# Three engines' loops over pairs of experts written out, copies of row numbers and masks left out, and one subtraction moved up in the gates' work

## The chip, the cores and the metric

The kernel runs on one core of a Trainium2 chip. Its time is device microseconds (us) from the first to the last instruction on that core. The engines are TensorE (PE; PEld is its weight load), VectorE (DVE), ScalarE (ACT), GpSimd (POOL) and SyncE (SP). SP and POOL issue the DMAs; POOL's are mostly indirect ones, which gather or scatter rows by a list of row numbers.

## The reference

The input is 4096 tokens of 256 float32 values. Three layers follow one another: half a mixture-of-experts layer, an attention over 1024 fixed keys and values, and the same mixture-of-experts layer again.

```python
x = x + 0.5 * _L0_ffn_ref(_layernorm(x), Wg, W_in, W_out)
x = x + _L0_attn_ref(_layernorm(x), key_param_tokens, value_param_tokens)
x = x + 0.5 * _L0_ffn_ref(_layernorm(x), Wg, W_in, W_out)
# _L0_ffn_ref: E, K, F = 8, 2, 512; C = ceil(K * S / E * 1.25) = 1280
probs = softmax(xf @ Wg); top_vals, top_idx = top_k(probs, 2)
loc = rank of each (choice, token) within its expert; keep = loc < C
gates = top_vals * keep, divided by their sum
a, g = split(inp @ W_in[e]);  out_e = (gelu(a) * g) @ W_out[e]
y = sum over the two choices of gate * out_e[row]
```

## The kernel before, in words

An expert has room for 1280 tokens. They are worked on in five chunks of 256 (`CPE` = 5); two experts make a pair of ten chunks (`PAIR` = 10), and four pairs a layer (`NPAIR` = 4). A chunk has four steps (`FT` = 4, one for each 128 of the 512 hidden columns), so a pair has 40 steps. All products are formed from a high and a low part of each operand (three matmuls for one, `PRODUCTS`), so each operand needs a high part (a cast on ACT) and a low part (a subtraction on DVE).

How a chunk runs. POOL gathers its 256 rows of normed tokens, with each token's two gates beside them, into `slots` (`load_slots`, two indirect DMAs of 128 rows). PE turns them (L605) into the bank `TP`; ACT writes the high part of `xT` (L850, `slots_hi`) and DVE the low part (L1105, `slots_lo`). In each step PE forms both halves of the hidden columns (`front`, L623), ACT takes the gelu (L855), DVE multiplies (L1134) and splits the product into `m_ring` (L1136, L1138), and PE forms the second product two steps later (`back`, L636). At the end of a chunk DVE adds the gated result to rows of the running sums (`add_result`, L1155). POOL gathers those rows ahead of it (`load_sums`, L425) and scatters them back behind it (`store_sums`, L434). The first sums of an expert may be gathered only when all of the expert before it are stored (`all_stored_before`).

The engines run on their own and meet at semaphores; each one's order is that of the code. PE's code is written out for all four pairs. On POOL, DVE, ACT and SP the first three pairs are a hardware loop (`Fori`) and the last one is written out behind it. Inside the loops a wait compares a semaphore with a register. POOL's indirect DMAs take their row numbers from `cur_in` and `cur_out`, and DVE its mask from `cur_mask`: two-deep buffers of one expert each, into which POOL copies an expert's columns of `rows_in`, `rows_out` and `choice_mask` (L389, L395, three small copies for each expert). POOL waits for its own copy ahead of the next gather (L458, L459).

The start of a layer. DVE makes the row numbers (`route_rows`), splits half of the first expert's weights (L1084), makes the gates (`gates`, L1088 to L1099) and then the first `slots_lo` (L1105). SP waits for the gates, stores them (L286), issues the next expert's weights (L261, L265), waits until the first four chunks have been gathered (L293) and writes the gates beside the normed tokens (L294). POOL gathers the first four chunks (L401), makes three copies, gathers the gates of these chunks (L417), waits for SP's L294 (`gates_added`), and enters its loop: copy, L409, L425.

## Time and profile before

| | |
|---|---|
| median of 3 runs | 1105.9 us (1101.24 to 1108.8) |
| the profiled execution | 1103.28 us, of which the span is 1101.5 us |
| PE busy | 1020.6 us (93%) |
| DVE busy | 771.9 us (70%) |
| POOL busy | 665.8 us (60%) |
| ACT busy | 413.8 us (38%) |

The first expert layer runs from about 82 to 454 us of the span, the attention from there to about 694 us, and the second expert layer from about 721 us to the end. In both expert layers the granted clock is at its higher level from a few us after the start.

### The profile page before, as it was taken

Reading aid. Unit: us, or ns where it says so; the run is one execution under the profiler, and the core shown is the slowest. Engines: PE = TensorE matmul, PEld = TensorE weight load, DVE = VectorE, ACT = ScalarE, POOL = GpSimd, SP = SyncE. Lnnn points to the kernel's source line nnn. Section 1 sums busy time; section 2 is a strip of 40 time slices with the busy share of each in tenths; the row PEclk is TensorE's granted clock in tenths of the full one; section 3 lists DMA queues with packets and bytes.
Section 4 is the critical chain, followed back from the end, with each engine's and each line's share of the span. In section 5 each row is a group of like instructions: output and inputs, shape, how many; then the busy total and the mean of one; then the engine's idle time right before and its main releaser. Section 6 shows DMA issues by size and latency. Waiting matters only on the chain. (4 is left out here: it accounts for less than half of the span.)

```text
span 1101.5 us, 22318 instructions
## 1 busy us (share of the span) xinstructions
PE 1020.6 (93%) x7922; PEld 990.6 (90%) x7922; DVE 771.9 (70%) x2326; ACT 413.8 (38%) x830; POOL 665.8 (60%) x686
## 2 busy tenths in 40 slices
PE   5859999999999999599999999579999999999996
PEld 4848999999999999588999999479999999999996
DVE  7895877767777687455666655667768787777864
ACT  5623232222322222177777776322222222232221
POOL 5226767777776776444444444177777776777764
PEclk9858999999999999899999999679999999999999
DMA  8645333333333322331100111153343243432220
GB/s 268 203 137 123 115 112 108 114 109 107 107 109 112 97 70 77 125 125 37 41 27 33 40 39 39 58 119 118 116 110 97 90 134 108 118 97 75 59 67 23
DMA packets 73750, 106.42 MB, mean 97 GB/s; under 512 B 21918, under 2 KB 54690, under 8 KB 73584
## 3 DMA queue, kind: packets, MB, share of 16 engines
q0 software_dynamic: 23680, 56.62, 18.3%
q1 hardware_dynamic: 49968, 48.45, 13.9%
q8 instruction: 63, 1.03, 0.4%
q14 instruction: 39, 0.32, 0.1%
HBM read 81.98 MB, written 37.95 MB: 109 GB/s over the span
## 5 line engine op out<-in xcount | busy, mean ns | idle before, releaser
L623 PE MATMUL bank<-xT,w_hl 128*128 128x256 f32 x3840 | 521.2, 286 | 5.0 <-DVE xT L1105 5.0
L623 PEld LDWEIGHTS bank<-xT,w_hl 128*128 128x128 f32 x3840 | 484.9, 193 | 5.8 <-DVE xT L1105 5.8
L855 ACT ACTIVATE act<-bank 128x256 f32<-128x256 f32 x320 | 122.6, 383 | 530.2 <-PE bank L623 530.2
L636 PE MATMUL bank<-w_hl,m_ring 128*128 128x256 f32 x1920 | 283.6, 284 | 4.8 <-DVE m_ring L1138 4.8
L636 PEld LDWEIGHTS bank<-w_hl,m_ring 128*128 128x128 f32 x1920 | 253.0, 192 | 6.7 <-DVE m_ring L1138 6.2
L1134 DVE TENSOR_TENSOR act<-act,bank 128x256 f32<-128x256 f32 x320 | 133.6, 417 | 116.8 <-ACT act L855 110.5
L409 POOL DMA_INDIRECT slots<-normed_tokens,cur_in x144 | 146.7, 1019 | 66.2 <-issue 27.2
L1138 DVE TENSOR_TENSOR m_ring<-act,m_ring 128x256 fp32r<-128x256 f32 x320 | 137.1, 429 | 10.9
L535 POOL TENSOR_TENSOR sqsum<-sqsum,sq 128x512 f32<-128x512 f32 x56 | 74.2, 1325 | 107.7 <-ACT sq L927 107.6
L1136 DVE CAST m_ring<-act 128x256 fp32r<-128x256 f32 x320 | 103.6, 324 | 11.0
L434 POOL DMA_INDIRECT token_sums<-slots,cur_out x80 | 85.4, 1068 | 38.4 <-issue 24.0
L434 POOL DMA_INDIRECT out_x<-slots,cur_out x80 | 85.9, 1073 | 37.5 <-issue 24.1
L425 POOL DMA_INDIRECT slots<-out_x,cur_out x80 | 84.3, 1054 | 37.6 <-issue 23.3
L425 POOL DMA_INDIRECT slots<-token_sums,cur_out x80 | 87.6, 1094 | 31.0 <-issue 24.2
L1272 DVE TENSOR_TENSOR w_hl<-act,w_hl 128x512 fp32r<-128x512 f32 x64 | 44.2, 691 | 88.3 <-ACT w_hl L918 88.2
L1155 DVE SCALAR_TENSOR_TENSOR slots<-bank,slot_gate,slots 128x256 f32<-128x256 f32 x160 | 69.6, 476 | 50.6 <-DMA slots<-token_sums,cur_out 26.7
L729 PEld LDWEIGHTS bank<-val,w_hl 128*128 128x128 f32 x768 | 100.2, 191 | 5.0
L716 PE MATMUL bank<-w_hl,keyT 128*128 128x512 f32 x384 | 102.6, 404 | 0.7 <-ACT w_hl L901 0.7
L729 PE MATMUL bank<-val,w_hl 128*128 128x256 f32 x768 | 101.7, 283 | 0.0
L716 PEld LDWEIGHTS bank<-w_hl,keyT 128*128 128x128 f32 x384 | 69.2, 192 | 13.0 <-ACT w_hl L901 1.1
L605 PE MATMUL bank<-ident,slots 128*128 128x128 f32 x320 | 49.8, 280 | 12.6 <-DMA slots<-normed_tokens,rows_in 6.3
L805 ACT ACTIVATE xn<-x,shift,rstd 128x256 f32<-128x256 f32 x94 | 48.7, 590 | 26.1 <-POOL shift L363 26.1
(136 smaller groups left out, 979.2 us busy)
## 6 DMA issues: line engine op xcount, KB each, us to landing
normed_tokens<-xn SPq DMA_DIRECT2D x16, 516.0 KB, 3.6
w_raw<-in_L_ffn_W_in SPq DMA_DIRECT2D x32, 256.0 KB
w_raw<-in_L_ffn_W_in SPq DMA_DIRECT2D x16, 384.0 KB, 3.0
w_raw<-in_L_ffn_W_out SPq DMA_DIRECT2D x16, 384.0 KB
x<-in_L_attn_inputs SPq DMA_DIRECT2D x8, 512.0 KB, 8.5
out_x<-x SPq DMA_DIRECT2D x8, 512.0 KB, 2.9
x<-token_sums SPq DMA_DIRECT2D x7, 512.0 KB, 7.1
slots<-normed_tokens,cur_in POOLq DMA_INDIRECT x144
```

The source lines that it names most:

```text
L409: nc.gpsimd.indirect_dma_start(out=slot_in[q % IN_BUFS][:, s, :], out_offset=None, in_=xnorm, in_offset=bass.IndirectOffsetOnAxis(ap=cur_i ...
L425: nc.gpsimd.indirect_dma_start(out=sum_rows[q % 2][:, s, :], out_offset=None, in_=sums[layer], in_offset=bass.IndirectOffsetOnAxis(ap=cur_ ...
L434: nc.gpsimd.indirect_dma_start(out=sums[layer], out_offset=bass.IndirectOffsetOnAxis(ap=cur_out[:, q // CPE, n:n + 1], axis=0), in_=sum_ro ...
L535: nc.gpsimd.tensor_tensor(sqsum[:, c % 2, :], sqsum[:, c % 2, :], sq[:, n % 2, :], ALU.add).then_inc(sq_added, 1)
L623: mm = nc.tensor.matmul(bank[s % 4][:, half * SW:(half + 1) * SW], w_in_hl[:, (q // CPE) % 2, a, kt, f0:f0 + P], xT[:, q % 2, c, kt, 0:SW] ...
L636: mm = nc.tensor.matmul(bank[4 + q % 2][:, sl * D:(sl + 1) * D], m_ring[:, s % 4, a, sl * P:(sl + 1) * P], w_out_hl[:, q // CPE, c, ft, :] ...
L716: mm = nc.tensor.matmul(bank[n % 2][:], keyT[:, a, kt, st * P:(st + 1) * P], aT[:, c % 2, b, kt, :], start=(m == 0 and kt == 0), stop=(m = ...
L729: mm = nc.tensor.matmul(bank[2 + 2 * (c % 2) + t // 2][:, (t % 2) * D:(t % 2 + 1) * D], ring[:, n % RING, a, t * P:(t + 1) * P], val[:, b, ...
L855: nc.scalar.activation(m_act[:, s % 4, :], bank[s % 4][:, 0:SW], ACT.Gelu).then_inc(gelu_done, 1)
L1134: nc.vector.tensor_tensor(h, h, bank[s % 4][:, SW:2 * SW], ALU.mult).then_inc(hid_done, 1)
L1136: nc.vector.tensor_copy(m_ring[:, s % 4, HI, :], h).then_inc(hid_hi, 1)
L1138: nc.vector.tensor_tensor(m_ring[:, s % 4, LO, :], h, m_ring[:, s % 4, HI, :].bitcast(F32), ALU.subtract).then_inc(hid_ready, 1)
```

## The change

On POOL, ACT and DVE the loop over the first three pairs becomes a Python loop, so that its code stands four times. The gathers and scatters take their row numbers straight from `rows_in` and `rows_out`, and DVE its mask from `choice_mask`; the three buffers, their copies and their waits go, and so do the semaphore steps (`pool_step`) that carried POOL's register waits. SP's loop stays. The first `slots_lo` of a layer moves from behind the gates to behind the first reciprocal in them.

```diff
@@ experts, on POOL @@
-                copies = [layer * 6 * NPAIR]
-                def copy_rows(cur, rows, b, e):
...
-                    nc.gpsimd.tensor_copy(cur[:, b, :], rows[:, cols]).then_inc(cur_ready, 1)
-                def copy_mask(b, e):
...
-                    nc.gpsimd.tensor_copy(cur_mask[:, b, :, :], choice_mask[:, cols, :]).then_inc(cur_ready, 1)
-                def load_slots(q):
+                def load_slots(i, q):
                     for s in range(SL):
-                        n = q % CPE * SL + s
+                        col = (2 * i + q // CPE) * ST_E + q % CPE * SL + s
...
-                            in_offset=bass.IndirectOffsetOnAxis(ap=cur_in[:, q // CPE % 2, n:n + 1], axis=0)).then_inc(slot_loaded[q % IN_BUFS], 16)
+                            in_offset=bass.IndirectOffsetOnAxis(ap=rows_in[:, col:col + 1], axis=0)).then_inc(slot_loaded[q % IN_BUFS], 16)
...
                 def pair(i, last):
                     for q in range(PAIR):
                         b, j = divmod(q, CPE)
-                        if j == 0 and not (last and b == 1):
-                            copy_rows(cur_in, rows_in, 1 - b, i * 2 + (b + 1))
-                        if j == 1 and not (last and b == 1):
-                            copy_rows(cur_out, rows_out, 1 - b, i * 2 + (b + 1))
-                        if j == 2 and not (last and b == 1):
-                            copy_mask(1 - b, i * 2 + (b + 1))
                         if not (last and q + 4 >= PAIR):
-                            pool.wait_ge(cur_ready, i * 6 + copies[0])
-                            pool.sem_inc(pool_step, 1)
-                            load_slots(q + 4)
+                            load_slots(i, q + 4)
                         if j == 0:
                             all_stored_before(i, q)
-                            pool.sem_inc(pool_step, 1)
                             load_sums(i, q)
...
-                copy_rows(cur_in, rows_in, 0, 0)
                 pool.wait_ge(rows_ready, 4 * (layer + 1))
-                copy_mask(0, 0)
-                copy_rows(cur_out, rows_out, 0, 0)
                 pool.wait_ge(gates_stored, 16 * (layer + 1))
-                pool.wait_ge(cur_ready, copies[0])
...
-                with pool.Fori(0, NPAIR - 1) as i:
+                for i in range(NPAIR - 1):
                     pair(i, False)
-                copies[0] -= 6
                 pair(NPAIR - 1, True)
@@ experts, on ACT @@
-                with act_e.Fori(0, NPAIR - 1) as i:
+                for i in range(NPAIR - 1):
@@ gates and experts, on DVE @@
+            def first_slots_lo(layer):
+                dve.wait_ge(xT_hi, layer * LAYER_CHUNKS + 1)
+                nc.vector.tensor_tensor(xT[:, 0, LO, :, 0:SW], TP[:].rearrange("p (k n) -> p k n", k=KT),
+                                        xT[:, 0, HI, :, 0:SW].bitcast(F32), ALU.subtract).then_inc(xT_ready, 1)
...
                 link(nc.vector.reciprocal(gate_t[:, 2, :], gate_t[:, 1, :]))
+                first_slots_lo(layer)
                 link(nc.vector.tensor_tensor(gate_t[:, 0, :], gate_t[:, 0, :], gate_t[:, 2, :], ALU.mult))
...
-                    dve.wait_ge(cur_ready, i * 6 + (layer * 6 * NPAIR + (2 if q < CPE else 5)))
+                    n = (2 * i + q // CPE) * ST_E + q % CPE * SL
                     nc.vector.tensor_tensor(both_gates[:], slot_in[q % IN_BUFS][:, :, D:DR],
-                                            cur_mask[:, q // CPE, q % CPE * SL:(q % CPE + 1) * SL, :], ALU.mult).then_inc(gate_masked, 1)
+                                            choice_mask[:, n:n + SL, :], ALU.mult).then_inc(gate_masked, 1)
...
-                slots_lo(0, 0)
                 for s in range(LAG):
                     front(0, s)
-                with dve.Fori(0, NPAIR - 1) as i:
+                for i in range(NPAIR - 1):
```

The first place is DVE's gates in the first layer (`sq` holds the exponentials and the gates, `half_gate` what SP stores). Before, and then in the change:

```order
L1091 RECIPROCAL sq<-sq 128x32 [waits dve_link]
L1092 TENSOR_TENSOR sq<-sq 128x32 [waits dve_link]
L1093 TENSOR_TENSOR half_gate<-sq 128x32 [waits dve_link]
L1097 RECIPROCAL sq<-sq 128x32 [waits dve_link]
L1099 SCALAR_TENSOR_TENSOR half_gate<-half_gate,sq 128x32
L1105 TENSOR_TENSOR xT<-bank,xT 128x512 [waits xT_hi]
L1134 TENSOR_TENSOR act<-act,bank 128x256 [waits gelu_done]
```

```order
L1062 RECIPROCAL sq<-sq 128x32 [waits dve_link]
L1055 TENSOR_TENSOR xT<-bank,xT 128x512 [waits xT_hi,dve_link]
L1064 TENSOR_TENSOR sq<-sq 128x32
L1065 TENSOR_TENSOR half_gate<-sq 128x32 [waits dve_link]
L1069 RECIPROCAL sq<-sq 128x32 [waits dve_link]
L1071 SCALAR_TENSOR_TENSOR half_gate<-half_gate,sq 128x32
L1106 TENSOR_TENSOR act<-act,bank 128x256 [waits gelu_done]
```

The subtraction with its wait for ACT's `xT_hi` now stands ahead of the last seven instructions that make the gates.

The second place is POOL's entry into the first pair of a layer, from the last gather of gates to the first scatter of results. Before, and then in the change:

```order
L417 DMA slots<-token_gates,rows_gate 128x2 [waits slot_loaded3]
L493 UNCONDITIONAL_BRANCH [waits gates_added]
L389 COPY cur_in<-rows_in 128x10
L409 DMA slots<-normed_tokens,cur_in 128x258 [waits cur_ready]
L409 DMA slots<-normed_tokens,cur_in 128x258
L425 DMA slots<-token_sums,cur_out 128x256 [waits slot_stored0,slot_stored1]
L434 DMA token_sums<-slots,cur_out 4096x256 [waits result_added]
```

```order
L399 DMA slots<-token_gates,rows_gate 128x2 [waits slot_loaded3]
L391 DMA slots<-normed_tokens,rows_in 128x258 [waits gates_added]
L391 DMA slots<-normed_tokens,rows_in 128x258
L407 DMA slots<-token_sums,rows_out 128x256 [waits slot_stored1,slot_stored0]
L416 DMA token_sums<-slots,rows_out 4096x256 [waits result_added]
```

The wait for `gates_added` now stands on the gather itself, and the copy between them is gone.

The third place is DVE's way from one pair to the next. Before, the pass ends in a branch; in the change the next pair's code follows:

```order
L1155 SCALAR_TENSOR_TENSOR slots<-bank,slot_gate,slots 128x256 [waits gate_picked,sum_loaded1,second_done]
L1155 SCALAR_TENSOR_TENSOR slots<-bank,slot_gate,slots 128x256
L1169 REGISTER_ALU
L1169 COMPARE_AND_BRANCH
L1134 TENSOR_TENSOR act<-act,bank 128x256 [waits gelu_done]
```

```order
L1127 SCALAR_TENSOR_TENSOR slots<-bank,slot_gate,slots 128x256 [waits gate_picked,sum_loaded1,second_done]
L1127 SCALAR_TENSOR_TENSOR slots<-bank,slot_gate,slots 128x256
L1106 TENSOR_TENSOR act<-act,bank 128x256 [waits gelu_done]
L1108 CAST m_ring<-act 128x256 [waits hid_done]
L1110 TENSOR_TENSOR m_ring<-act,m_ring 128x256 [waits hid_hi]
```

The vector work keeps its order; the register work and the branch are gone.

## Rows read from the trace of the kernel before

**Rows 1.** The page's part 1, PE: busy time, share of the span, instructions.

```profile
PE 1020.6 (93%) x7922; PEld 990.6 (90%) x7922; DVE 771.9 (70%) x2326; ACT 413.8 (38%) x830; POOL 665.8 (60%) x686
```

**Rows 2.** Waits, whole span: engine line waited for: us in total, times, longest us.

```profile
PE bank L623 <- DVE xT L1105: 5.0, 2, 2.6
PE bank L636 <- DVE m_ring L1138: 4.8, 6, 1.6
...
DVE act L1134 <- issue: 5.8, 2, 3.0
```

**Rows 3.** Timeline, PE's stalls: start us, us, instruction, count, [idle before <-releaser].

```profile
111.69 0.98 PE L636 MATMUL bank<-w_hl,m_ring 128*128 128x256 f32 x6 [0.96 <-DVE m_ring L1138]
...
262.65 0.98 PE L636 MATMUL bank<-w_hl,m_ring 128*128 128x256 f32 x6 [0.87 <-DVE m_ring L1138]
...
827.42 0.99 PE L636 MATMUL bank<-w_hl,m_ring 128*128 128x256 f32 x6 [0.73 <-DVE m_ring L1138]
...
920.02 0.98 PE L636 MATMUL bank<-w_hl,m_ring 128*128 128x256 f32 x6 [1.65 <-DVE m_ring L1138]
```

**Rows 4.** Timeline, DVE's first work after its branch: layer one, then layer two.

```profile
186.80 0.41 DVE L1134 TENSOR_TENSOR act<-act,bank 128x256 f32<-128x256 f32 x1
...
826.10 0.42 DVE L1134 TENSOR_TENSOR act<-act,bank 128x256 f32<-128x256 f32 x1 [2.79 <-issue]
...
918.71 0.42 DVE L1134 TENSOR_TENSOR act<-act,bank 128x256 f32<-128x256 f32 x1 [3.04 <-issue]
```

**Rows 5.** Waits of DVE alone, 1006 to 1096 us: the last pair, already written out.

```profile
DVE act L1134 <- ACT act L855: 20.2, 29, 1.4
DVE slots L1155 <- PE bank L636: 0.8, 1, 0.8
```

**Rows 6.** Timeline, the gates of layer one on DVE, and ACT's high part.

```profile
82.82 0.35 DVE L1091 RECIPROCAL sq<-sq 128x32 f32<-128x32 f32 x1
83.21 0.19 DVE L1092 TENSOR_TENSOR sq<-sq 128x32 f32<-128x32 f32 x1
...
85.06 0.68 DVE L1105 TENSOR_TENSOR xT<-bank,xT 128x512 fp32r<-128x512 f32 x1
...
83.22 0.59 ACT L850 CAST xT<-bank 128x512 fp32r<-128x512 f32 x1 [3.79 <-PE bank L605]
```

**Rows 7.** Stretches: length, busy us (instructions) of each engine, PEclk, DMA share, GB/s.

```profile
82.00:90.00 8.00, 5.29 (x24) 4.92 (x25) 4.25 (x16) 2.25 (x3) 5.65 (x9) 0.51 0.56 124
```

**Rows 8.** The chain of waits in layer two (start us, us, what), then timelines.

```profile
732.40 6.74 DMA normed_tokens<-half_gate
...
739.40 0.40 POOL L389 COPY cur_in<-rows_in 128x10 int32 x1 [0.56 <-DMA normed_tokens<-half_gate]
740.60 0.97 POOL L409 DMA_INDIRECT slots<-normed_tokens,cur_in  x1 [0.80 <-POOL cur_in L389]
...
101.73 0.19 POOL L389 COPY cur_in<-rows_in 128x10 int32 x1 [1.47 <-DMA normed_tokens<-half_gate]
102.72 1.00 POOL L409 DMA_INDIRECT slots<-normed_tokens,cur_in  x1 [0.80 <-POOL cur_in L389]
...
716.40 0.20 DVE L1060 TENSOR_SCALAR rows_in<-sq 128x80 int32<-128x80 f32 x1
...
716.88 1.05 POOL L401 DMA_INDIRECT slots<-normed_tokens,rows_in  x1 [19.01 <-DVE rows_in L1060]
```

**Rows 9.** Timeline before the stall at 262 us: POOL, then DVE.

```profile
248.13 1.58 POOL L434 DMA_INDIRECT token_sums<-slots,cur_out  x1 [2.36 <-issue]
...
251.00 0.22 POOL L389 COPY cur_out<-rows_out 128x10 int32 x1
252.06 1.23 POOL L409 DMA_INDIRECT slots<-normed_tokens,cur_in  x1 [0.83 <-POOL cur_out L389]
...
256.33 1.00 POOL L425 DMA_INDIRECT slots<-token_sums,cur_out  x1 [0.30 <-issue]
...
260.48 0.88 DVE L1155 SCALAR_TENSOR_TENSOR slots<-bank,slot_gate,slots 128x256 f32<-128x256 f32 x2 [2.75 <-PE bank L636]
```

More of the change, by code:

```diff
@@ L109, in macaron_kernel @@
         choice_mask = sb("choice_mask", [P, ST_ALL, K])
-        cur_in = sb("cur_in", [P, 2, ST_E], I32)
-        cur_out = sb("cur_out", [P, 2, ST_E], I32)
-        cur_mask = sb("cur_mask", [P, 2, ST_E, K])
         slot_gate = sb("slot_gate", [P, 2, SL])
@@ L190, in macaron_kernel @@
         totals_done, rows_ready, exp_in, exp_done = sem("totals_done"), sem("rows_ready"), sem("exp_in"), sem("exp_done")
-        cur_ready, pool_step = sem("cur_ready"), sem("pool_step")
         gates_ready, gates_stored, gates_added = sem("gates_ready"), sem("gates_stored"), sem("gates_added")
@@ L382, in experts @@
             def experts(layer):
-                copies = [layer * 6 * NPAIR]
-                def copy_rows(cur, rows, b, e):
-                    copies[0] += 1
-                    cols = slice(e * ST_E, (e + 1) * ST_E) if isinstance(e, int) else bass.ds(e * ST_E, ST_E)
-                    nc.gpsimd.tensor_copy(cur[:, b, :], rows[:, cols]).then_inc(cur_ready, 1)
-                def copy_mask(b, e):
-                    copies[0] += 1
-                    cols = slice(e * ST_E, (e + 1) * ST_E) if isinstance(e, int) else bass.ds(e * ST_E, ST_E)
-                    nc.gpsimd.tensor_copy(cur_mask[:, b, :, :], choice_mask[:, cols, :]).then_inc(cur_ready, 1)
                 def load_first(q):
@@ L423, in load_sums @@
                     for s in range(SL):
-                        n = q % CPE * SL + s
+                        col = (2 * i + q // CPE) * ST_E + q % CPE * SL + s
                         nc.gpsimd.indirect_dma_start(
                             out=sum_rows[q % 2][:, s, :], out_offset=None, in_=sums[layer],
-                            in_offset=bass.IndirectOffsetOnAxis(ap=cur_out[:, q // CPE, n:n + 1], axis=0),
+                            in_offset=bass.IndirectOffsetOnAxis(ap=rows_out[:, col:col + 1], axis=0),
                             bounds_check=TOKENS - 1, oob_is_err=False).then_inc(sum_loaded[q % 2], 16)
@@ L432, in store_sums @@
                     for s in range(SL):
-                        n = q % CPE * SL + s
+                        col = (2 * i + q // CPE) * ST_E + q % CPE * SL + s
                         nc.gpsimd.indirect_dma_start(
-                            out=sums[layer], out_offset=bass.IndirectOffsetOnAxis(ap=cur_out[:, q // CPE, n:n + 1], axis=0),
+                            out=sums[layer], out_offset=bass.IndirectOffsetOnAxis(ap=rows_out[:, col:col + 1], axis=0),
                             in_=sum_rows[q % 2][:, s, :], in_offset=None,
```

2 lines of the change are left out of this document (removed).

## The prediction, made before the changed kernel's time was known

> **What bounds the kernel now.** I read the page's part 1 first: PE is busy 93% of the span [rows 1], so whatever the change takes from another engine counts only where PE waits for that engine. The view of waits, for PE, gives the size of the whole prize: in the two expert layers PE waits 5.0 us, twice, for the first low part of `xT`, and 4.8 us, six times, for `m_ring` [rows 2]. Four of the six `m_ring` waits hold 4.21 us of the 4.8 [rows 3]; the timeline of PE shows nothing else between them. The reader is to see there how small the room is: even if all 9.8 us went, 1% would not be gained (11 us). Then I asked for each of these waits what DVE had waited for itself.
>
> At 827 and 920 us DVE stands idle for 2.79 and 3.04 us ahead of its first work in a new pass of the loop, and the releaser is "issue", which means that nothing in the profile holds it [rows 4]. These are the passes' ends in the second layer. In the first layer the same place has no idle time at all (the row at 186.80 has no bracket). In the whole span DVE's L1134 has just these two "issue" waits, 5.8 us [rows 2].
>
> At 262 us DVE is late because it waited 2.75 us ahead of L1155 [rows 9]. The row names PE, but POOL issued the second gather of that chunk's running sums only at 256.33, behind a copy, two gathers and a first sum gather; I read it as a wait for that DMA, and POOL as the engine that is late. At 111 us it is the first result of the layer, whose sums POOL can gather only after SP's write of the gates [rows 8].
>
> **The change part by part.**
>
> *The branch on DVE goes.* PE lost 0.73 and 1.65 us behind the two idle passes [rows 3], so 2.4 us come back. Nothing else is late there: the last pair is written out already, and over its 90 us DVE waits for ACT's gelu and once for PE, with no "issue" in the list [rows 5]. Lower bound 0 (if the cause is not the branch), upper 2.4. The Trainium skill, "Runtime: NRT & Kernel Launch", section "Instruction fetch mechanics", says that a taken branch to code outside the two pages held forces a fetch and a stall. By that rule read without the rows, each of DVE's four taken branches would stall, and at 1.2 us each (the mean of the two measured) the term would be 4.8 us; the trace agrees for two of the four and shows the other two free, so the term stays at 2.4.
>
> *The branches on ACT and POOL go.* No row shows PE or DVE late behind them. Zero; cover is PE's own work, and without it the price would be at most what DVE's branch costs.
>
> *The copies on POOL go.* One copy with the wait for it costs POOL 252.06 - 251.00 = 1.06 us from copy to gather, where gather follows DMA at 0.30 us otherwise [rows 9]: 0.76 us net. There are three for each expert, and all but one lie beside PE's work. The one on the path is that at 251.00: the scatter ahead of it (248.13) was held 2.36 us for a result, so earlier copies are absorbed there, and only this one delays the gathers behind it. The stall of 0.87 us shrinks by 0.76 (bounds 0, if the DMA is not what DVE waited for, and 0.87). Late next is the same DMA, by 0.1 us.
>
> *POOL's entry into a layer.* In the second layer the gates' write lands at 732.40 + 6.74 = 739.14, and the gather L409 starts at 740.60 [rows 8]. With the wait on the gather itself I take the delay of the nearest such row: L401 starts 716.88 - (716.40 + 0.20) = 0.28 us after DVE's row numbers. So 739.42, which is 1.18 us earlier. In the first layer, with the same 0.26 us from landing to copy, the landing is at 101.47 and the gather comes at 101.75 and not 102.72: 0.97 us.
>
> *The subtraction inside the gates.* It needs ACT's high part, done at 83.22 + 0.59 = 83.81 [rows 6]. DVE gets there at 83.17, waits 0.64 us, works 0.68 us, and L1092 starts near 84.5 instead of 83.21. PE's first products start about 1.2 us earlier (85.74 less 84.5), at the lower clock level (0.51 is granted there [rows 7]), so worth 0.6 us of work at the upper one. But all gates are 1.25 us later, and behind them, in SP's order: the store of the gates, the six loads of the next expert's weights, and the write of the gates beside the tokens, for which POOL waits. SP issues that write when the first gathers have landed, not when the gates are ready, but its packets stand behind the weights in SP's queue. So it lands 0 to 1.25 us later. Against POOL's 0.97 and 1.18 that leaves -0.3 to +0.97 us in the first layer, -0.1 to +1.18 in the second. No row decides within that; I take the middles, 0.35 and 0.55. PE's earlier start adds nothing to it: PE meets the first result sooner and waits for the same DMA chain (0.96 us today [rows 3]).
>
> *The sum.* 2.4 + 0.76 + 0.35 + 0.55 = 4.1 us. Against the profiled execution's own 1103.28 us that is 1099.2. The profiled execution lies under the median shown (1105.9); the mean of it and the three runs is 1104.8, which is what I hold a median of new runs against: **1100.7 us**.
>
> **The rivals.**
>
> *A: more comes back.* The gates' write does not move, the first results are ready in time, and all of the 4.8 us at `m_ring` goes with the 2.4 us that PE starts sooner in the two layers: 7.2 us, 1097.6. For it: POOL's chain does get shorter at each expert's start. Against it: PE's gain at the start is at the lower clock level.
>
> *B: the change hardly shows.* The copies and the branch were cover for something that then ends last, the landing of the sums (DMA latency, untouched) and the later gates: only about 0.5 us is left, 1104.3. For it: the row at 260.48 names PE and not POOL, and two of four branches were free anyway.
>
> *C: slower.* Written-out code has to be fetched as it goes. If DVE stood once in each pair's code as it stood behind those two branches, PE would lose 1.2 us in each of eight pairs, 9.6 us, and the time would be 1104.8 - 4.1 + 9.6 = 1110.3. It decides from more than three such stalls (4.1 / 1.2). Against it: the last pair's waits [rows 5] show none. The same section of the Trainium skill says that purely sequential fetch is mostly hidden, and the trace agrees with that in the last pair.
>
> That the change leaves DVE's branch out, or that POOL's copies go, cannot fail: the order of both engines shows it.
>
> **How the numbers follow.** Forecast 0.55, A 0.2, B 0.19, C 0.06. The runs shown spread from 3.6 under to 4.0 over 1104.8, so a median of a few may lie 2 to 3 us off by itself. The lower end is A with that, 1097.6 - 3.1 = 1094.5; the upper end is B with that, 1104.3 + 2.7 = 1107. The upper half of C is left out, and a tenth of the rest. About 1%, 11 us, is what a measurement of this kernel tells from no change. Faster by more than that would need 1093.8: only A with a favourable draw, and a little of the forecast, 0.1. Slower by more needs 1116.8: C at twice its price, or an unfavourable draw, 0.05. Within 1%: 0.85.
>
> **What would show each step.** Branch: no "issue" idle of 2 us or more on DVE's L1106 (the former L1134) in the expert layers, and no PE stall near the second layer's second and third pair. If DVE has such idle times at new places, C holds. Copies: the stall at about 262 us shrinks to 0.1 us, and POOL's gather follows the scatter at 0.3 us. Entry: the gather waits 0.3 us after the landing of the gates' write; how much later that write lands than 101.5 and 739.1 us, counted from the row numbers, decides the two middles. Subtraction: PE's wait for `xT` falls from 5.0 to about 2.6 us over both layers, while SP's store of the gates comes 1.25 us later. The prediction is wrong if PE stalls on something that has no row here, such as weights that come too late for ACT, since they are issued 1.25 us later too.

## The result, and the profile after

The changed kernel takes **1098.02 us** (median of 5 runs, 1097.09 to 1098.41); the kernel before, on the same chip, 1103.89 (5 runs, 1101.24 to 1108.8). The ratio is **0.9938, 95% interval 0.9911 to 0.9964**. Two later sets of runs on other chips gave 0.9949 (0.9932 to 0.9966) and 0.993 (0.9913 to 0.9946). So the kernel is about 0.6% faster, under the 1% named as what a measurement of it can tell from no change, but the intervals stay clear of 1.

The profiled execution took 1098.02 us itself, with a span of 1096.2 us (1101.5 before). Its page has for the engines, to be read against [rows 1]:

```profile
PE 1022.1 (93%) x7922; PEld 992.3 (91%) x7922; DVE 777.3 (71%) x2326; ACT 414.0 (38%) x830; POOL 649.4 (59%) x638
```

POOL has 48 instructions fewer, the copies; PE does what it did. The waits of PE and DVE over the whole span, to be read against [rows 2] (engine, line and what it waited for: us in total, times, longest):

```profile
PE bank L589 <- DVE xT L1055: 2.9, 2, 1.5
...
PE bank L602 <- DVE m_ring L1110: 0.9, 3, 0.5
...
DVE act L1106 <- ACT act L821: 136.3, 202, 1.9
```

PE's wait for `m_ring` fell from 4.8 to 0.9 us, that for the first `xT` from 5.0 to 2.9. DVE's "issue" row at the gelu's product is gone. None of PE's four stalls of [rows 3] is there any more; where the first one was, the same six products now start without a bracket, that is, without idle time ahead of them:

```profile
110.64 0.98 PE L602 MATMUL bank<-w_hl,m_ring 128*128 128x256 f32 x6
```

**Where the time came from.** PE's time can be cut at the transposes that open each chunk (L605 before, L571 after). In an undisturbed stretch one chunk follows the other in 9.07 us, so the 35 chunks behind the first four need 317.4 us. For the second layer these 35 lie between two rows of transposes, first before, then after:

```profile
754.69 0.60 PE L605 MATMUL bank<-ident,slots 128*128 128x128 f32 x4
...
1075.02 0.60 PE L605 MATMUL bank<-ident,slots 128*128 128x128 f32 x4
```

```profile
752.22 0.60 PE L571 MATMUL bank<-ident,slots 128*128 128x128 f32 x4
...
1069.65 0.60 PE L571 MATMUL bank<-ident,slots 128*128 128x128 f32 x4
```

In the two profiled executions:

| stretch (us) | before | after | gained | forecast |
|---|---|---|---|---|
| layer one, first four chunks | 34.93 | 33.41 | 1.52 | 0.35 |
| layer one, the next 35 | 318.97 | 317.43 | 1.54 | 0.76 |
| layer two, first four chunks | 33.54 | 32.64 | 0.90 | 0.55 |
| layer two, the next 35 | 320.33 | 317.43 | 2.90 | 2.4 |
| ahead of, between and behind these | 393.69 | 395.32 | -1.63 | 0 |

The sum is 5.2 us, which is what the spans differ by. The layers gave 6.9 us. Of the 1.63 us that the rest took back, 1.05 lie between the layers, and the record does not tie that to the change: the same stretch took 284.9 to 286.2 us in the profiles of the experiments below, 286.1 in one that keeps all three loops and 285.1 in one that has none. Once the granted clock has risen, only the fourth chunk of each layer is still long in the changed kernel, by 0.40 and 0.60 us.

The first four chunks have to be read with care, because the profiles scatter there. In three profiles of the changed kernel they took 33.2 to 33.5 us in the first layer and 32.3 to 33.8 in the second. In the five profiles that keep POOL's copies and steps and the subtraction's old place (the kernel before and four of the experiments below) they took 34.6 to 37.2 and 33.5 to 35.0. Part of that is the clock. Counted from a layer's first transposes, the granted clock rose from 1.2 to 2.4 GHz after 7.69 and 6.93 us in the profile before and after 7.99 and 5.83 us in the one of the change. By that, about half a microsecond of the second layer's 0.90 is the clock (an estimate: 1.1 us less at half speed).

### The profile page after: what moved, and what is told of

The parts are those of the page before. It is cut to its first block, busy times and chain, and to the rows that moved or that the text cites. A ratio compares the mean times of both kernels' runs of the same rounds, so it can differ in the third digit from the quotient of the medians.

```text
span 1096.2 us, 21094 instructions
## 1 busy us (share of the span) xinstructions
PE 1022.1 (93%) x7922; PEld 992.3 (91%) x7922; DVE 777.3 (71%) x2326; ACT 414.0 (38%) x830; POOL 649.4 (59%) x638
## 4 chain that ended last, share of the span: by engine, by line
PE 86%; DVE 7%; issue 2%; POOL 2%; ACT 1%; DMA 1%; POOLq 0%; SPq 0%; DVEq 0%
PE bank L589 41%; PE bank L602 20%; PE bank L682 8%; PE bank L695 7%; PE bank L571 3%; PE bank L534 2%; PE bank L555 1%; PE bank L525 1%; POOL slots L399 1%; PE bank L667 1%; DVE idx L952 1%; DVE stats L933 1%; PE bank L704 1%; DVE slots L976 0%; POOL slots L383 0%
## 5 line engine op out<-in xcount | busy, mean ns | idle before, releaser
L391 POOL DMA_INDIRECT slots<-normed_tokens,rows_in x144 | 146.4, 1016 | 45.2 <-issue 37.3
L416 POOL DMA_INDIRECT token_sums<-slots,rows_out x80 | 88.4, 1105 | 48.3 <-DVE slots L1127 24.9
L1108 DVE CAST m_ring<-act 128x256 fp32r<-128x256 f32 x320 | 108.2, 338 | 11.0
L416 POOL DMA_INDIRECT out_x<-slots,rows_out x80 | 86.5, 1081 | 46.2 <-DVE slots L1127 26.1
L407 POOL DMA_INDIRECT slots<-out_x,rows_out x80 | 83.4, 1043 | 42.3 <-issue 22.0
L407 POOL DMA_INDIRECT slots<-token_sums,rows_out x80 | 83.3, 1041 | 39.4 <-issue 20.6
L1127 DVE SCALAR_TENSOR_TENSOR slots<-bank,slot_gate,slots 128x256 f32<-128x256 f32 x160 | 69.5, 475 | 14.5 <-PE bank L602 4.1
L571 PE MATMUL bank<-ident,slots 128*128 128x128 f32 x320 | 49.6, 279 | 12.7 <-DMA slots<-normed_tokens,rows_in 6.3
```

The costliest lines, as they stand in the source:

```text
L391: nc.gpsimd.indirect_dma_start(out=slot_in[q % IN_BUFS][:, s, :], out_offset=None, in_=xnorm, in_offset=bass.IndirectOffsetOnAxis(ap=rows_ ...
L407: nc.gpsimd.indirect_dma_start(out=sum_rows[q % 2][:, s, :], out_offset=None, in_=sums[layer], in_offset=bass.IndirectOffsetOnAxis(ap=rows ...
L416: nc.gpsimd.indirect_dma_start(out=sums[layer], out_offset=bass.IndirectOffsetOnAxis(ap=rows_out[:, col:col + 1], axis=0), in_=sum_rows[q ...
L571: mm = nc.tensor.transpose(TP[:, kt * SW + s * P:kt * SW + (s + 1) * P], slot_in[q % IN_BUFS][:, s, kt * P:(kt + 1) * P], ident[:])
L1108: nc.vector.tensor_copy(m_ring[:, s % 4, HI, :], h).then_inc(hid_hi, 1)
```

## The experiments

All experiments are read by the same cut. "Long by" is a chunk's length less 9.07 us; chunks are counted from 0 in the first layer and from 40 in the second.

**DVE's loop alone.** The kernel before, with this:

```diff
-                with dve.Fori(0, NPAIR - 1) as i:
+                for i in range(NPAIR - 1):
```

> The kernel before with DVE's loop alone written out; ACT, POOL and SP keep theirs, and all copies stay. Theory (the branch on DVE costs PE 0.73 and 1.65 us of idle in the second layer, and a little more to start again): no issue idle of 2 us or more on DVE in the expert layers, the second layer 2.4 to 2.9 us shorter, the first unchanged with its stalls of about 0.96 and 0.87 us. Rival (the idle time belongs to the second layer's traffic and not to the branch): DVE still stands about 3 us near the second layer's second and third pair, and nothing is won.

Measured: 0.9982 of the kernel before (0.9966 to 0.9998), 1106.33 us against 1107.74. The second layer's 35 chunks took 317.43 us, 2.90 less than before and what the changed kernel has; chunks 51 and 61, long by 1.00 and 1.91 before, are not long any more. The first layer's 35 stayed at 318.94, with chunk 19 long by 1.51. DVE's first product behind the place of the branch in the second layer (826.10 in [rows 4]), and PE at the stall that stays:

```profile
828.32 0.41 DVE L1134 TENSOR_TENSOR act<-act,bank 128x256 f32<-128x256 f32 x1
...
265.83 0.98 PE L636 MATMUL bank<-w_hl,m_ring 128*128 128x256 f32 x6 [1.25 <-DVE m_ring L1138]
```

DVE no longer stands idle there (the row has no bracket), and the stall near 262 us has nothing to do with DVE's branch.

The layers together are no shorter in this profile, 708.6 us against 707.8, because their first four chunks took 37.24 and 35.01 us. In the first layer PE stood idle for 1.83 us ahead of the first result, and right behind that the granted clock fell to its lower level for 3.4 us:

```profile
113.40 0.98 PE L636 MATMUL bank<-w_hl,m_ring 128*128 128x256 f32 x6 [1.83 <-DVE m_ring L1138]
...
114.70:118.20 3.50, 3.50 (x19) 0.51 0.61 187
```

(The second row is a stretch as in [rows 7], with PE alone: 19 products at a granted clock of 0.51.) That makes chunk 3 long by 3.58 us, of which 1.7 are the clock (an estimate: half of 3.4). The same happened in the profile of POOL's loop written out below, behind 2.15 us of idle time, and in no profile of the changed kernel. So a late first result can cost more than the stall itself; how often, the record does not tell.

**Why two of the four branches stall.** The kernel before, with 47 steps of a semaphore that nobody waits for at DVE's start; then the same with 24. Nothing else is changed, all three loops stay.

```diff
+            for _ in range(47):
+                dve.sem_inc(spare, 1)
```

> The kernel before, with 47 steps of a semaphore that nobody waits for at DVE's start, which moves all of DVE's later code by 47 instructions and changes nothing else. My theory: DVE's idle time of 2.8 and 3.0 us behind the second layer's taken branches (826.10, 918.71) comes from where the loop's code lies. The loop is 277 instructions long; in the first layer it lies within two blocks of 256, in the second it begins near the end of a block and ends in the third one, so that its beginning is no longer held (the Trainium skill, Runtime: NRT & Kernel Launch, Instruction fetch mechanics). Moved by 47, the first layer's loop lies over three blocks and the second's over two: idle times of 2.5 to 3.1 us behind both branches of the first layer, PE losing 0.5 to 1.7 us behind each, and none in the second layer. Rival: the idle time belongs to the second layer, by what its memory traffic does to a fetch: it stays at the second layer's two branches, and the first layer has none.

> The kernel before, with 24 steps of a semaphore that nobody waits for at DVE's start, so that all later code of DVE lies 24 instructions further on. With 47 the idle time behind DVE's branches went from the second layer to the first one (191.11 and 283.44, 2.84 and 2.96 us). Theory (the code's place): with 24 neither layer's loop of 277 instructions reaches into a third block of 256, so no idle time over 2 us behind a branch in either layer, and chunks 4 to 39 take 317.4 us in the second and 317.4 to 319 in the first. Rival: any added code at DVE's start moves the stall to the first layer; then the picture is that of 47.

One run was made of each, 1105.96 us with 47 and 1104.95 with 24, so only the profiles are read. With 47 (DVE's first work behind the first layer's branches, then PE's products that waited for it):

```profile
191.11 0.42 DVE L1135 TENSOR_TENSOR act<-act,bank 128x256 f32<-128x256 f32 x1 [2.84 <-ACT act L856]
...
283.44 0.42 DVE L1135 TENSOR_TENSOR act<-act,bank 128x256 f32<-128x256 f32 x1 [2.96 <-issue]
...
192.37 0.98 PE L637 MATMUL bank<-w_hl,m_ring 128*128 128x256 f32 x6 [2.13 <-DVE m_ring L1139]
...
284.90 0.98 PE L637 MATMUL bank<-w_hl,m_ring 128*128 128x256 f32 x6 [1.57 <-DVE m_ring L1139]
```

The idle time went over to the first layer, where chunks 11 and 21 are long by 2.39 and 1.83, and the second layer's 35 chunks took 317.43 us. (The first row names ACT, the second "issue"; the size and the place are the same.) With 24 steps no branch has idle time over 2 us in either layer. The second layer's 35 chunks took 317.73 us, the first layer's 319.17, with only chunk 19 long as in the experiment above. So the price of this loop's branch goes by where its code lies, not by the layer's traffic and not by added code as such. The Trainium skill, "Runtime: NRT & Kernel Launch", section "Instruction fetch mechanics", says that an engine holds two pages of 256 instructions and that a taken branch out of these must fetch first. The three placements (0, 24 and 47) agree with it, for a loop of 277 instructions. Counted in the traces, each loop's passes once, the second layer's loop begins 1070 or 1071 instructions behind the first's, 46 or 47 more than four pages, so 47 steps put the first loop about where in a page the second had stood. The idle time is either absent or, over all kernels that have it, 2.2 to 3.0 us.

**The copies alone.** The changed kernel with POOL's three copies per expert and their waits put back, into buffers that nothing reads:

```diff
+                        if j == 0 and not (last and b == 1):
+                            copy_rows(cur_in, rows_in, 1 - b, i * 2 + (b + 1))
...
                         if not (last and q + 4 >= PAIR):
+                            pool.wait_ge(cur_ready, copies[0])
                             load_slots(i, q + 4)
```

> The changed kernel with POOL's three copies for each expert put back, each with its wait, into the written-out code; the gathers still read the full lists, so the copies are read by nobody. Theory (a copy with its wait takes 0.76 us of POOL's time, and one stands between the landing of the gates' write and the next gather): POOL's gather after the landing is 1.0 us later again in both layers, the stall of about 0.9 us near 262 us in the first layer comes back in part, and the kernel is 1.5 to 2.5 us slower than the changed one. Rival (the copies lie beside PE's work, and what was won there came from the loop's register waits): the layers are as long as in the changed kernel, within 0.3 us.

Measured: 0.993 (0.9903 to 0.9956), no slower than the changed kernel (0.993 to 0.9949 in its three sets). The 35 chunks took 317.63 and 317.42 us, and chunk 19 is not long. Behind the landing of the gates' write the next gather came after 0.52 and 0.61 us, against 0.26 in the first profile of the changed kernel. **And with the steps:** the same, with the semaphore step between each wait and its DMA (`pool.sem_inc(pool_step, 1)`, four places) put back too.

> The changed kernel with POOL's three copies for each expert put back (into buffers that nothing reads) and, this time, the four kinds of semaphore steps (pool_step) too; with the copies alone the gather followed its copy at 0.27 us and the stall of the first layer at chunk 19 did not return (317.63 and 317.42 us for chunks 4 to 39 of the two layers). My theory: the step between the wait and the DMA is what made a copy dear in the loop: POOL can prepare the gather only when the step has gone. Then the gather follows its copy at 0.83 us again, and chunk 19 of the first layer is 0.8 to 1.5 us long again (about 318.5 to 319), the other layer at most 0.5 us longer. Rival: the register wait or the loop itself made it so; then the gather follows at 0.3 us or little more, and both layers stay at 317.4 to 317.7.

Measured: 0.9968 (0.9957 to 0.9979), where the changed kernel had 0.9949 in the same set (1099.97 and 1097.44 us). POOL at chunk 19, first with the copies alone, then with copies and steps; [rows 9] has the same place before:

```profile
247.48 0.22 POOL L389 COPY cur_out<-rows_out 128x10 int32<-128x10 int32 x1
247.97 1.01 POOL L409 DMA_INDIRECT slots<-normed_tokens,rows_in  x1 [0.27 <-POOL cur_out L389]
...
248.28 0.22 POOL L390 COPY cur_out<-rows_out 128x10 int32<-128x10 int32 x1
249.33 1.01 POOL L410 DMA_INDIRECT slots<-normed_tokens,rows_in  x1 [0.83 <-POOL cur_out L390]
```

One half of my theory held: the step makes the copy dear, 0.83 us from the copy's end to the gather and not 0.27. But the changed kernel does not start all its DMAs at 0.26 us: the scatters and gathers of sums for which POOL stood idle still start 0.77 to 0.86 us after their release, with no step in the code. There the trace has the wait on a register move ahead of the DMA, not on the DMA. The other half of my theory fell: both layers' 35 chunks took 317.43 us, and no stall came back at chunk 19. What grew is the start of each layer, to 34.32 and 33.66 us, because the ninth gather of slots starts 1.05 us behind the landing of the gates' write and not 0.26.

**POOL's loop alone.** So copies and steps do not bring the stall back by themselves. The kernel before with POOL's loop written out, copies and steps kept:

```diff
-                with pool.Fori(0, NPAIR - 1) as i:
+                for i in range(NPAIR - 1):
```

> The kernel before, with only POOL's loop written out; its copies and semaphore steps stay, and its waits are on constants. DVE and ACT keep their loops, and the subtraction stays behind the gates. Every kernel with POOL's loop has so far had a long chunk 19 in the first layer, unless DVE's branch fell there, and there the first result of each expert comes about 2.5 us late for six experts; every kernel without the loop comes back to time within five to ten chunks, also the one with copies and steps put back. Theory 1: the loop keeps POOL late (register arithmetic and the branch). Then here the results are on time by chunk 10 and chunks 4 to 39 of the first layer take 317.4 to 317.8 us (318.97 before), the second layer about 320 (DVE's branch stays), the time 1.0 to 1.5 us under the kernel before. Theory 2: the later entry together with copies and steps keeps POOL late. Then chunk 19 stays 0.8 to 1.5 us long and the time is that of the kernel before.

Measured: 0.9989 (0.9972 to 1.0007), no change. Chunk 19 is long by 1.39, the first layer's 35 chunks took 319.30. So the loop is not the cause, as theory 2 said. The view of waits shows how late POOL is: how often DVE, ahead of adding a result, waits for the gather of the first layer's running sums. The rows are those of before, of POOL's loop written out, of DVE's loop written out, of copies and steps put back, of the next experiment (the subtraction back behind the gates, no copies), and of the changed kernel:

```profile
DVE slots L1155 <- DMA slots<-token_sums,cur_out: 26.7, 16, 3.8
...
DVE slots L1154 <- DMA slots<-token_sums,cur_out: 29.0, 15, 5.1
...
DVE slots L1155 <- DMA slots<-token_sums,cur_out: 12.8, 5, 4.8
...
DVE slots L1161 <- DMA slots<-token_sums,rows_out: 4.3, 3, 3.4
...
DVE slots L1126 <- DMA slots<-token_sums,rows_out: 3.3, 2, 2.9
...
DVE slots L1127 <- DMA slots<-token_sums,rows_out: 3.3, 2, 2.9
```

POOL enters the first layer late in every kernel. Counted from the start of the next chunk, the first result is added at 21.1 us in the kernel before and at 20.8 in the changed one, where the first result of an expert is on time at 17.3. In the kernel before and with POOL's loop written out POOL stays behind: the first result of each of the next six experts is added 2.1 to 2.7 us late. With DVE's loop written out three are late by 2.4 to 2.5 us, up to chunk 15. In the changed kernel, and with copies and steps put back, POOL is on time by the second or third expert.

That lateness costs PE next to nothing until chunk 19 (0.18 us at chunk 8), and the trace shows what comes on top there. DVE's row at 260.48 in [rows 9] names PE, but the last of the 16 semaphore steps of the gather issued at 256.33 came at 260.40, so the prediction read it rightly as a wait for this DMA. It took 4.07 us to land. At the same time SP issued two loads of the next expert's weights, 384 KB. In the changed kernel the same gather is issued at 251.67 and landed at 253.78, in 2.11 us, and these two loads come behind it (first SP before, then POOL and SP after):

```profile
256.30 0.33 SPq L261 DMA_DIRECT2D w_raw<-in_L_ffn_W_in  x1
256.83 0.33 SPq L265 DMA_DIRECT2D w_raw<-in_L_ffn_W_out  x1
```

```profile
251.67 1.00 POOL L407 DMA_INDIRECT slots<-token_sums,rows_out  x1 [0.30 <-issue]
...
254.39 0.33 SPq L257 DMA_DIRECT2D w_raw<-in_L_ffn_W_in  x1
254.92 0.33 SPq L261 DMA_DIRECT2D w_raw<-in_L_ffn_W_out  x1
```

All 14 profiles divide by this. In the five in which chunk 19 is long, by 1.04 to 1.51 us, the loads run beside this gather and it takes 4.07 to 4.64 us; in the nine others they come after its landing and it takes 2.11 or 2.12. No run moved the loads alone, so that is read from the profiles and not tested. POOL's 113th indirect DMA, the scatter of 1.58 us in [rows 9], is slow just ahead of the stall too, but it takes 1.58 to 1.66 us in every profile, with the stall and without.

Why POOL stays late in one kernel and not in the other is open in part. Copies and steps go with it, and so does a late entry: the ninth gather of slots comes 24.9 us after the first in the kernel before and 26.2 with POOL's loop written out, but 23.35 with copies and steps put back, and 24.57 without copies (below). The entry alone does not decide: the second layer, entered at 23.6 to 25.1 us with copies and steps, catches up sooner. The kernel with copies and steps put back also differs from the kernel before in DVE's and ACT's loops and in the list that its gathers read, and no run separates these.

**The subtraction.** The changed kernel with `first_slots_lo` back behind the gates (as `slots_lo(0, 0)`), and the kernel before with only this subtraction moved up:

> The changed kernel with the first subtraction back behind the gates. Theory (with the subtraction inside, SP issues the next expert's weights 1.25 us later, the first gathers meet less traffic and land 1.3 to 1.5 us sooner after POOL's first issue, and so SP's write of the gates is issued sooner; in the first layer it lands 1.35 us sooner): here the write of the gates is issued again about 16 and 15.5 us after POOL's first gather (14.8 and 14.0 in the changed kernel), PE's first product waits 2.5 us again for the low part, and the layers are about 1 and 0.3 us longer than in the changed kernel. Rival as forecast (the write of the gates lands later or as late with the subtraction inside): the write lands here no later than in the changed kernel, and the layers are no longer.

> The kernel before with the first subtraction moved into the gates and nothing else. Theory: the write of the gates is issued about 1.3 to 1.5 us sooner after POOL's first gather than before (16.1 and 15.5 us there), PE's first product 1 us sooner, and about 1 us is won in the first layer and 0 to 0.5 us in the second. Rival as forecast (POOL's chain is not earlier and PE's earlier start is lost at the first result): within 0.3 us of before in each layer, or up to 1.25 us longer.

Measured with the subtraction back: 0.9945 (0.992 to 0.997), which the time alone does not tell from the changed kernel's 0.993 to 0.9949. The first four chunks took 34.43 and 33.88 us, 1.0 and 1.2 us more than in the first profile of the changed kernel, the 35 behind them 317.4. The first layer's 34.43 lies 1.0 us above all three profiles of the changed kernel; the second layer's 33.88 does not stand out, as one of the three has 33.83. The clock rose later here, after 9.15 and 7.21 us, which is 0.6 to 0.7 us of each difference by the same estimate. Measured with only the subtraction moved: 0.9973 (0.9955 to 0.999), with 34.59 and 34.73 us for the first four chunks against 34.93 and 33.54 before, and chunk 19 long by 1.04. Its four stretches add to only 0.5 us less, so its median is more than its profile explains; its ten runs lie up to 8.7 us apart.

The place where I had it wrong shows on SP's queue. Of the kernel before, then of the changed one, the gates' store and the write of the gates beside the tokens, in the first and the second layer:

```profile
85.17 0.34 SPq L286 DMA_DIRECT2D token_gates<-half_gate  x1
...
93.87 0.38 SPq L294 DMA_DIRECT2D normed_tokens<-half_gate  x1
...
723.99 0.33 SPq L286 DMA_DIRECT2D token_gates<-half_gate  x1
...
732.40 0.38 SPq L294 DMA_DIRECT2D normed_tokens<-half_gate  x1
```

```profile
86.86 0.34 SPq L282 DMA_DIRECT2D token_gates<-half_gate  x1
...
93.02 0.38 SPq L290 DMA_DIRECT2D normed_tokens<-half_gate  x1
...
723.94 0.33 SPq L282 DMA_DIRECT2D token_gates<-half_gate  x1
...
729.28 0.38 SPq L290 DMA_DIRECT2D normed_tokens<-half_gate  x1
```

Counted from POOL's first gather (77.80 and 716.88 before, 78.24 and 715.31 after), the store goes out 1.25 and 1.52 us *later*, and the write 1.3 and 1.6 us *sooner*. Over all profiles in which the weights stand ahead of it, the first layer's write is issued at 16.0 to 16.6 us where the subtraction stands behind the gates, and at 14.5 to 15.2 where it stands inside them; in the second layer at 15.3 to 15.8 and 13.7 to 15.4. SP holds the write for the first gathers, and the weights that it issues ahead of it run beside these gathers. Later weights go with sooner gathers.

**The write ahead of the weights.** That can be pushed further: in the changed kernel, SP's two lines exchanged.

```diff
-                load_weights(1)
                 add_gates(layer)
+                load_weights(1)
```

> The changed kernel, with SP's order turned round at each layer's start: it waits for the first gathers and issues the write of the gates (normed_tokens<-half_gate) ahead of the next expert's weights, not behind them. My theory: the write lands 7.5 to 8.5 us after its issue (22.31 less 14.78, 22.52 less 13.97 in the changed kernel, counted from the layer's first gather) because the weights' 1.5 MB stand ahead of it. Ahead of them it is issued at about the same place (14 to 15) and lands 2 to 4 us later; POOL's ninth gather comes at 17 to 19 instead of 22.6, and the two long chunks left (+0.40 and +0.60 us, the fourth of each layer) go: 0.5 to 1.0 us faster than the changed kernel. Rival: the weights, issued about 8 us later, then come late for ACT's casts of the second expert, which stand between its other work: PE waits several us at m_ring or xT within the first five chunks, and the kernel is slower than the changed one by 1 us or more. Second rival: the first sums are late for another reason, and the two long chunks stay: no difference.

Measured: 0.9954 (0.9937 to 0.997), 1098.03 us, 0.6 more than the changed kernel in the same set. The write is issued at 12.23 and 12.33 us: without the weights the first gathers land sooner, by 2.3 us or more in the first layer and 1.3 or more in the second, which bears out the step above. But the write still took 7.30 and 7.41 us to land, where behind the weights it had taken 7.42 and 7.56 in the same set, so the weights ahead of it were not what made it slow; that part of my theory fell. And POOL did not come sooner by as much:

```profile
99.40 0.94 POOL L399 DMA_INDIRECT slots<-token_gates,rows_gate  x1 [0.30 <-issue]
100.65 1.09 POOL L391 DMA_INDIRECT slots<-normed_tokens,rows_in  x1 [0.30 <-issue]
```

The ninth gather of slots (L391) follows the last of the eight gathers of gates at 0.30 us: it waits for POOL's own row, not for the write, which had landed at 98.19. So the changed kernel has two chains of nearly equal length here, the write and these eight gathers, and making the one 2.6 us shorter brought the ninth gather only 0.6 and 0.8 us forward. The first layer's first four chunks even took 33.74 us, with chunk 2 long by 0.99. The first rival shows here in small: the weights come too late for ACT. Its cast of them waits 4.22 us, the gelu and cast that PE needs next stand behind it, and PE then waits 0.54 us for `m_ring` at 103.92:

```profile
100.92 0.83 ACT L798 CAST w_hl<-w_raw 128x768 fp32r<-128x768 f32 x1 [4.22 <-DMA w_raw<-in_L_ffn_W_in]
```

**The sums first.** What is left, the fourth chunk, waits for the first running sums. On POOL, in the changed kernel, the first two gathers of sums of a layer go ahead of the fifth chunk's slots:

```diff
+                        first = i == 0 and q == 0
-                        if not (last and q + 4 >= PAIR):
+                        if not first and not (last and q + 4 >= PAIR):
                             load_slots(i, q + 4)
...
                             load_sums(i, q + 1)
+                        if first:
+                            load_slots(i, q + 4)
```

> The changed kernel, with one change of order on POOL at each layer's start: the running sums of the first two chunks are gathered ahead of the slots of the fifth one, not behind them. Theory: the two long chunks that are left (+0.40 to 0.53 at chunk 3, +0.49 to 0.60 at chunk 43) wait for these sums, which now come two gathers (2.6 us) earlier: the second gather of sums at about 24 us from the layer's first gather and not 26.5, the first result at 27 to 28 and not 29.2 to 30.4; the long chunks go, and the kernel is 0.8 to 1.1 us faster than the changed one. Rival: the slots of the fifth chunk, now 2.6 us later, come late for PE's transposes of it: they are on hand about 6 us ahead of time today, so this would show as a wait of PE for slots at chunk 4, and no gain. Second rival: what PE waits for there is the write's own landing or PE's clock; no difference.

> The changed kernel as it is, once more on the same chip as the others of this set, so that the kernel with the sums first is compared with it directly: 0.993 to 0.996 of the kernel before.

Measured: **1097.09 us** (1096.82 to 1098.47, 4 runs), the changed kernel 1098.73 (1098.49 to 1102.55, 6 runs) on the same chip; against the kernel before 0.991 (0.9892 to 0.9928). POOL at the first layer's start, and DVE's first result:

```profile
102.18 1.01 POOL L407 DMA_INDIRECT slots<-token_sums,rows_out  x1 [2.25 <-DMA normed_tokens<-half_gate]
...
107.53 0.96 POOL L391 DMA_INDIRECT slots<-normed_tokens,rows_in  x1 [0.30 <-DVE slots L1130]
...
106.45 0.88 DVE L1130 SCALAR_TENSOR_TENSOR slots<-bank,slot_gate,slots 128x256 f32<-128x256 f32 x2 [0.39 <-DMA slots<-token_sums,rows_out]
```

The first result comes 28.2 us after the first gather and not 30.4, chunks 3 and 43 are not long any more, and PE never waits for the fifth chunk's slots. This version beats both kernels, by 1.6 us and 10.7 us between medians on that chip. Its profile does not show the 1.6 us in the layers (701.1 us, between the 700.3 and 702.1 of three profiles of the changed kernel). In the second layer of this execution the granted clock rose from 1.2 to 2.4 GHz 7.8 us after the first chunk began, in those three after 5.4 to 5.8 us; 2 us more at half the clock take about 1 us (an estimate) from what the sums gained. One set of runs is all there is of this version.

## Why the prediction was right or wrong

The time lies within the range, 2.7 us under the forecast of 1100.7 and 0.4 us above rival A's 1097.6. The direction and the largest term were right; the sum was too small, and two of its terms had steps that failed. Of the 2.7 us, 0.9 are the base, 1104.8 where 1103.89 was measured, and 1.8 the sum, 4.1 forecast and 5.9 measured. That the layers gave 6.9 us in the profiles and the stretches outside them took 1.6 back was in no step. (One bound is added wrongly: 11 us over 1104.8 is 1115.8, not 1116.8. Nothing hangs on it.)

*DVE's branch: right, a little too small.* Forecast 2.4, measured 2.90 in the second layer, alone (first experiment) and in the change. I had added PE's two idle times; the two chunks were long by 1.00 and 1.91, as the products around a stall are also held a little. The upper bound should have come from the chunks' lengths.

*The copies: the term was half of what came, and its cause was wrong.* I had forecast 0.76 for one copy that delays one gather at 251 us. 1.54 us came. The price of a copy with its wait and step was read rightly, 0.76 us, but 0.56 of it needs the step (0.83 less 0.27). The stall at 262 us is not the delay of one gather: it is a lateness of POOL that lasts from the layer's entry, and a gather that then lands beside SP's loads in 4.07 us and not 2.11. I had taken that landing as given. Copies and steps put back in the changed kernel leave no stall, and a late entry without them leaves none either; what in the change ended the lateness is not singled out. That the branch of POOL costs nothing was right (0.9989); ACT's was not tried alone.

*POOL's entry: two steps failed.* "So it lands 0 to 1.25 us later" is wrong in its sign: I had written that SP issues the write when the first gathers have landed, and then went on as if only the weights ahead of it in the queue counted. Issued 1.3 to 1.6 us sooner, it landed 1.35 us sooner in the first layer and 0.25 later in the second; over the same profiles, at a mean of 22.9 for 24.3 us and 23.0 for 23.2. "PE's earlier start adds nothing to it" fell as well: PE's first product came 1.14 and 0.90 us earlier, and since POOL's chain came earlier too, that was kept. Returning the subtraction alone gave back 1.0 and 1.2 us against one profile, where 0.9 us was forecast for both entries together; only the first layer's share is clear of the scatter, and part of it is the clock. So the size of this term stays rough. What was right there: the gather follows the landing at 0.26 us in both layers (forecast 0.28), and PE's wait for `xT` fell to 2.9 us (2.6). The rows of the gates in the changed kernel:

```profile
84.36 0.69 DVE L1055 TENSOR_TENSOR xT<-bank,xT 128x512 fp32r<-128x512 f32 x1 [0.75 <-ACT xT L816]
84.96 0.18 DVE L1064 TENSOR_TENSOR sq<-sq 128x32 f32<-128x32 f32 x1
...
85.10 2.29 PE L589 MATMUL bank<-xT,w_hl 128*128 128x256 f32 x9 [1.47 <-DVE xT L1055]
```

DVE waits 0.75 us for ACT (forecast 0.64) with the gates queued behind it, as the prediction said.

*Rival A* came nearest, with `m_ring` all but gone and PE's start kept; it had assumed that the write does not move. *Rival B*, 0.5 us left of everything, fell with the 5.9 us measured; DVE's loop alone took 2.9 us out of the second layer, and the landing of sums that it took as untouched went from 4.07 to 2.11 us where the stall had been. *Rival C* fell in the changed kernel: written-out code fetched no more, and no "issue" time came up behind a pair. The page's row for the queue of instructions, before and after:

```profile
q14 instruction: 39, 0.32, 0.1%
```

```profile
q14 instruction: 37, 0.30, 0.1%
```

## What to carry to other kernels

A stall that a trace shows at one place can be the end of a lateness that began long before, here at the layer's entry: count how often the waiting engine had to wait without cost to PE (here 16 waits of DVE for sums, of which, behind the first chunks, one cost PE more than 1 us), and look at what else moved data in the one that cost something, before pricing the instructions in front of the stall. When an instruction moves, follow what each queue behind it is held for: SP's write was held by gathers, so later weights made it sooner. And a loop's branch can be free in one place and leave an engine idle for 3 us in another; some dozens of dummy instructions ahead of it tell in one run whether it is the place.

## What the runs showed of the hardware

- Behind DVE's taken branch stands no idle time or 2.2 to 3.0 us of it, by where the loop's code lies; 24 dummy instructions ahead of it took the cost away, 47 carried it to the other layer.
- With a semaphore step between a wait and an indirect DMA, the DMA starts 0.80 to 0.83 us after its release ([rows 8], [rows 9], copies and steps put back); with the wait on the DMA itself 0.26 to 0.27 us. With a register move in between, it is 0.77 to 0.86 us in the changed kernel.
- One indirect gather of running sums took 4.07 to 4.64 us to land in the five profiles in which 384 KB of weights were loaded beside it, and 2.11 or 2.12 in the nine in which they were not.
- POOL's 113th indirect DMA took 1.58 to 1.66 us in all 14 profiles, where its neighbours mostly take 1.0 to 1.2; no run here tells why.
- The write of two gates beside each of 4096 tokens takes 7.3 and 7.4 us to land with the weights issued behind it, and 6.7 to 9.0 us with them ahead.
- Behind 1.83 and 2.15 us of idle time of PE at a layer's first result, the granted clock fell to 1.2 GHz for 3.4 us, in two profiles.
- The changed kernel's runs lie within 1.3 us in two of three sets and within 4.1 in the third (4 to 6 runs), those of the kernel before over 5 to 8 us on the same chips (5 to 17 runs).
